# Keys and first attention as one program, and another order of TensorE's work between the FFN and the query stage

### What is the reference?

```python
def L0_xattn(xq, ctx):            # 8 heads of 64 along the last axis
    q, k, v = proj(Wq, bq, xq), proj(Wk, bk, ctx), proj(Wv, bv, ctx)
    p = softmax(q_heads @ k_heads.T / 8)        # 64 x 64 for each head
    return proj(Wo, bo, p @ v_heads)

def L0_ffn(x):                    # quantised: int4 rows in, ternary weights
    g, u = bitlinear(int4(x), w_gate), bitlinear(int4(x), w_up)
    return bitlinear(int8(u * relu(g) ** 2), w_down)

def L1_xattn(q, ctx):             # linear attention
    qh, kh = softmax(Wq @ q, over 64 of a head) / 8, softmax(Wk @ ctx, over 512)
    out = Wo @ ((kh @ vh.T) applied to qh) + bo
    return out / norm(out) * g * 8

x = x + L0_xattn(layernorm(x), ctx)
x = x + L0_ffn(layernorm(x))
x = x + L1_xattn(layernorm(x), ctx)
x = x + L1_ffn(layernorm(x))      # a projection and experts
```

### What does the change do?

`key_side` becomes a class whose parts for each engine are called at the head of the parts of `attention0`, in one block. SyncE loads the first attention's two context tiles in the key stage, into the key stage's own two context buffers, which now live on; the negated means are formed there too, and xn gets room at the end of the weight ring. On TensorE the last gathering product of the last tile stands behind the first projections, and its products with `wv_wo` behind the first value projections. SyncE waits for the last M before its loop of later loads. In the query stage psX and psF change banks, so that psX shares one with the down product of tile 14 and psF with that of tile 15; the first two slots are written out in a new order, with eight idle products, and the down product of tile 15 stands behind the first `turn`. The FFN's residual sums and row statistics of the last three tiles come in other slots.

```diff
-def key_side(nc, a, k):
-    with ExitStack() as ctx:
-        s = Scope(nc, ctx, "keys")
+class KeySide:
+    def __init__(self, nc, a, k, s, near):
...
-        block = s.block()
...
-        @block.sync
-        def _(sp):
+        def on_sync(sp):
...
+                if t == TILES - 2:
+                    for i in range(2):
+                        sp.wait_ge(lo_ok, TILES - 1 + i)
+                        load_context0(sp, a, k, i)
             sp.wait_ge(two_in, 16 * 8)
...
                     if c == 1 and t == TILES - 1:
                         begin_x(dve)
                         end_x(dve)
+                        dve.tensor_scalar(k.nmean0[:, :], k.mv[:, :, 0], -1.0, None, ALU.mult).then_inc(k.nmean0_ok, 1)
...
+        def tensor_matrix(pe, t):
+            pe.wait_ge(gT_ok, t + 1)
+            wait(pe, M_ok, t)
+            if t == CAST - 1:
+                pe.wait_ge(inv_ok, 1)
+            for n in range(HEADS):
+                mm = pe.matmul(chunk(psM, n // 2)[HALF[n % 2], :], gT[:, n * D:(n + 1) * D], k.wv_wo[:, n, :],
+                               start=True, stop=True)
+            mm.then_inc(m_ps, 1)
...
-            for t in range(TILES + 1):
+            for t in range(TILES):
                 for c in range(NC):
                     if t + 1 + (c + 1) // NC < TILES:
                         keys(t + 1 + (c + 1) // NC, (c + 1) % NC)
-                    if t < TILES:
-                        turn(t, c, 0)
-                        turn(t, c, 1)
-                    if c > 0 and t < TILES:
+                    turn(t, c, 0)
+                    turn(t, c, 1)
+                    if c > 0:
                         gather(t, c - 1)
                     if c == 0 and t > 0:
                         gather(t - 1, NC - 1)
                     if c == 2 and t > 0:
-                        matrix(t - 1)
+                        tensor_matrix(pe, t - 1)
...
+            return gather
...
-def attention0(nc, a, k):
+def keys_and_attention0(nc, a, k, key):
...
-            load_context0(sp, a, k, 0)
-            load_context0(sp, a, k, 1)
+            key.on_sync(sp)
+            sp.wait_ge(key.M_ok, TILES)
             for i in range(TILES):
                 if i >= 2:
                     sp.wait_ge(v_ps, i - 1)
                     load_context0(sp, a, k, i)
...
+            key.on_gpsimd(pool)
             pool.wait_ge(nmean_ok, 1)
             normed(0)
             normed(1)
...
-            dve.tensor_scalar(nmean[:, :], k.mv[:, :, 0], -1.0, None, ALU.mult).then_inc(nmean_ok, 1)
+            key.on_vector(dve)
             dve.wait_ge(nmean_ok, 1)
+            dve.wait_ge(key.two_in, 16 * 8)
...
+            key.on_scalar(act)
+            act.wait_ge(key.two_in, 16 * 8)
             heads(0)
             values(0)
...
+            gather = key.on_tensor(pe)
+            pe.wait_ge(key.row_ok, 10)
             projections(0)
+            gather(TILES - 1, NC - 1)
             values(0)
+            key.tensor_matrix(pe, TILES - 1)
             for i in range(TILES + 1):
                 if i < TILES:
                     scores(i)
+                if i == 1:
+                    pe.wait_ge(key.M_ok, TILES)
...
-        r1 = [s.sb(f"r1{n}", [P, L])[:, :] for n in range(3)]
+        r1 = [k.cf[0][:, :], k.cf[1][:, :], s.sb("r12", [P, L])[:, :]]
...
+        psX = s.ps("psX", [P, 2, 512])
         psF = s.ps("psF", [P, 512])
-        psX = s.ps("psX", [P, 2, 512])
...
-        DOWN = {0: TILES - 2, 3: TILES - 1}
-        RESULT = {0: TILES - 3, 1: TILES - 2, 3: TILES - 1}
+        RESULT = {0: TILES - 3, 2: TILES - 2, 4: TILES - 1}
+        ROW_STATS = {5: TILES - 3, 6: TILES - 2, 8: TILES - 1}
...
-                if g - 1 in RESULT:
-                    row_stats(RESULT[g - 1])
+                if g in ROW_STATS:
+                    row_stats(ROW_STATS[g])
...
                 if g == 0:
-                    pe.wait_ge(ff.x_ok, TILES)
+                    pe.wait_ge(ff.x_ok, TILES - 1)
...
+                    if t == 0:
+                        pe.wait_ge(ff.x_ok, TILES)
                     pe.wait_ge(qT_ok, NC * t + NC)
...
-            for g in range(LAST):
+            queries(0)
+            queries(1)
+            idle_products(pe, k, psX[:, 0, :], 4)
+            shift(0)
+            fold(0)
+            down(TILES - 2)
+            shift(1)
+            for g in range(2, LAST):
                 t, c = g // NC, g % NC
                 if is_slot(g):
                     queries(g)
                 if is_slot(g - 1):
                     fold(g - 1)
-                if g in DOWN:
-                    down(DOWN[g])
+                if g == 2:
+                    idle_products(pe, k, psX[:, 0, :], 4)
                 if is_slot(g - 3):
                     turn(g - 3)
+                if g == 3:
+                    down(TILES - 1)
...
+        room = k.ring[:, :, :].rearrange("p u f -> p (u f)")[:, RING * FF - 2 * L:]
+        k.xn0 = [room[:, p * L:(p + 1) * L] for p in range(2)]
...
-                    c = Scope(nc, ctx_c, "all")
-                    k.cf = [c.sb(f"cf{p}", [P, L]) for p in range(2)]
-                    key_side(nc, a, k)
+                k.cf = k.ctx_n = [w.sb(f"cf{p}", [P, L]) for p in range(2)]
+                with ExitStack() as ctx_k:
+                    key = KeySide(nc, a, k, Scope(nc, ctx_k, "keys"), Scope(nc, ctx_w, "key"))
...
-                attention0(nc, a, k)
+                keys_and_attention0(nc, a, k, key)
```

More of the change, by code:

```diff
@@ L371, in key_side @@
         (hi_ok, lo_ok, csT_in, cT_ok, k_ps, mk_ok, ek_ok, t_ps, eT_act, eT_dve, g_ps, gT_ok, m_ps, rl_ok,
-         M_ok) = (s.sem(n) for n in (
+         M_ok) = (near.sem(n) for n in (
              "hi_ok lo_ok csT_in cT_ok k_ps mk_ok ek_ok t_ps eT_act eT_dve g_ps gT_ok m_ps rl_ok M_ok").split())
-        wa_act, wa_dve, sum_ok, sum_ps, inv_ok, pad_ok, round_ok, clip_ok, cast_ok, st_ok, mv_ok = (s.sem(n) for n in (
+        wa_act, wa_dve, sum_ok, sum_ps, inv_ok, pad_ok, round_ok, clip_ok, cast_ok, st_ok, mv_ok = (near.sem(n) for n in (
             "wa_act wa_dve sum_ok sum_ps inv_ok pad_ok round_ok clip_ok cast_ok st_ok mv_ok").split())
-        turn_in = [s.sem(f"turn_in{p}") for p in range(2)]
-        zero_ok, ident_ok, const_ok, wk_in, wq_in, vo_in, two_in, w_ps, wkhi_ok, w_ok, row_ok = (s.sem(n) for n in (
+        turn_in = [near.sem(f"turn_in{p}") for p in range(2)]
+        zero_ok, ident_ok, const_ok, wk_in, wq_in, vo_in, two_in, w_ps, wkhi_ok, w_ok, row_ok = (near.sem(n) for n in (
             "zero_ok ident_ok const_ok wk_in wq_in vo_in two_in w_ps wkhi_ok w_ok row_ok").split())
@@ L500, in _, with on_gpsimd @@
             sp.wait_ge(turn_in[1], turned_by(UNITS - 1))
-        @block.gpsimd
-        def _(pool):
+        def on_gpsimd(pool):
             def high(t):
@@ L551, in _, with on_vector @@
                     joined(t + 1)
-        @block.vector
-        def _(dve):
+        def on_vector(dve):
             def low(t):
@@ L700, in _, with on_scalar @@
                         end_x(dve)
-        @block.scalar
-        def _(act):
+                        dve.tensor_scalar(k.nmean0[:, :], k.mv[:, :, 0], -1.0, None, ALU.mult).then_inc(k.nmean0_ok, 1)
+        def on_scalar(act):
             def exponentials(t, c):
@@ L745, in _, with on_tensor @@
                         act_x(act)
-        @block.tensor
-        def _(pe):
+        def tensor_matrix(pe, t):
[7 more added lines that the diff above has]
+            mm.then_inc(m_ps, 1)
+        def on_tensor(pe):
             def keys(t, c):
@@ L781, in gather @@
                 mm.then_inc(g_ps, 1)
[L783 to L791, removed]
             def turned_keys():
@@ L858, in _ @@
                         pe.matmul(psM[:, 0:3], k.ones32[:, :], asum[:, :], start=True, stop=True).then_inc(sum_ps, 1)
+            return gather
+        self.on_sync, self.on_gpsimd, self.on_vector, self.on_scalar, self.on_tensor = (
+            on_sync, on_gpsimd, on_vector, on_scalar, on_tensor)
+        self.tensor_matrix, self.M_ok, self.two_in, self.row_ok = tensor_matrix, M_ok, two_in, row_ok
 def load_context0(sp, a, k, i):
@@ L864, in load_context0 @@
     sp.dma_start(k.ctx_n[i % 2][:, :], nat[i]).then_inc(k.ctx_in[i % 2], 16)
-def attention0(nc, a, k):
+def keys_and_attention0(nc, a, k, key):
     with ExitStack() as ctx:
         s = Scope(nc, ctx, "att0")
-        k.ctx_n = [s.sb(f"ctx_n{p}", [P, L]) for p in range(2)]
         late = k.late = Shared()
@@ L877, in attention0 @@
         ctx_n, ctx_in = k.ctx_n, k.ctx_in
-        nmean = s.sb("nmean", [P, TILES])
-        xn = [s.sb(f"xn{p}", [P, L]) for p in range(2)]
+        nmean, nmean_ok = k.nmean0, k.nmean0_ok
+        xn = k.xn0
         qk = s.sb("qk", [P, 2, 2, NC, D])
@@ L894, in attention0 @@
         psWO = s.ps("psWO", [P, 2, 512])
-        (nmean_ok, xn_ok, qk_ps, qk_ok, v_ps, v_ok, s_ps, mx_ok, sh_ok, ex_ok, sm_ok, rs_ok, pn_ok, w_ps, wp_ok, o_ps, x_ok,
```

(13 more changed lines are left out.)

### What does the profiler show before the change?

One profiled execution on the slowest core, in us unless ns is written; L12 is line 12 of the kernel. 1 busy time (PEld: TensorE's weight loads), 2 busy tenths in 40 slices (PEclk: granted clock), 3 DMA queues, 4 the chain that ended last, 5 costly groups with the idle time before them and its releaser, 6 DMA issues. The chain is left out here.

```text
span 725.5 us, 17708 instructions
## 1 busy us (share of the span) xinstructions
PE 670.4 (92%) x6640; PEld 341.2 (47%) x6640; DVE 578.4 (80%) x957; ACT 486.1 (67%) x869; POOL 371.8 (51%) x360
## 2 busy tenths in 40 slices
PE   6999999999978778799999969999999999987997
PEld 2454545454545556444444424444444444433643
DVE  7888888989736678589999858888889889867355
ACT  4878766767526666577677626888888888865340
POOL 3010129677414675332112347888888888743234
PEclk9999999999999999999999989999999999999999
DMA  7367967978323322023424210000000000026506
GB/s 206 101 151 179 261 229 157 225 169 183 61 82 102 77 70 77 10 54 64 83 56 82 54 34 1 1 0 1 1 1 2 1 1 2 1 44 109 83 1 231
DMA packets 109495, 58.90 MB, mean 81 GB/s; under 512 B 93860, under 2 KB 93860, under 8 KB 109412
## 3 DMA queue, kind: packets, MB, share of 16 engines
q1 hardware_dynamic: 108660, 57.25, 33.6%
q10 hardware_dynamic: 752, 0.52, 0.3%
HBM read 32.00 MB, written 4.19 MB: 50 GB/s over the span
## 5 line engine op out<-in xcount | busy, mean ns | idle before, releaser
L1473 POOL TENSOR_TENSOR query_qn<-query_eq,query_rq 128x1024 f32<-128x1024 f32 x64 | 121.9, 1905 | 35.9 <-DVE query_rq L1391 34.1
L709 ACT ACTIVATE keys_ek<-keys_psK,keys_mk 128x512 f32<-128x512 f32 x128 | 86.8, 683 | 37.8 <-DVE keys_mk L564 36.3
L1382 DVE TENSOR_REDUCE query_mq<-query_psQ 128x16 bf16<-128x1024 f32 x64 | 76.5, 1195 | 26.1 <-PE query_psQ L1572 26.1
L564 DVE TENSOR_REDUCE keys_mk<-keys_psK 128x2 f32<-128x1024 f32 x64 | 77.7, 1217 | 7.3 <-PE keys_psK L756 6.9
L1388 DVE TENSOR_REDUCE query_lq<-query_eq 128x16 f32<-128x1024 f32 x64 | 77.3, 1208 | 1.3 <-ACT query_eq L1493 0.5
L1493 ACT ACTIVATE query_eq<-query_psQ 128x1024 f32<-128x1024 f32 x64 | 65.7, 1026 | 16.1 <-PE query_psQ L1586 15.0
L1597 PE MATMUL query_psX<-all_ident,query_qn 128*128 128x128 f32 x512 | 69.9, 279 | 1.9 <-DVE all_x_res L1210 0.9
L767 PE MATMUL keys_psT<-all_ident,keys_ek 128*128 128x128 f32 x512 | 69.9, 280 | 0.0
L779 PE MATMUL keys_psG<-keys_eT,keys_cT 128*64 128x512 f32 x256 | 69.0, 617 | 1.0 <-issue 0.9
L1500 ACT ACTIVATE query_qT<-query_psX 128x1024 f32<-128x1024 f32 x64 | 65.7, 1027 | 4.2 <-PE query_psX L1597 4.2
L767 PEld LDWEIGHTS keys_psT<-all_ident,keys_ek 128*128 128x128 f32 x512 | 54.8, 141 | 27.8 <-issue 20.4
(11 more groups left out here) (275 smaller groups left out, 1386.7 us busy)
## 6 DMA issues: line engine op xcount, KB each, us to landing
all_ring<-in_L_ffn_w_down_dram SPq DMA_DIRECT2D x8, 688.0 KB, 4.9
all_ring<-in_L_ffn_w_gate_dram SPq DMA_DIRECT2D x10, 512.0 KB, 4.7
all_ring<-in_L_ffn_w_up_dram SPq DMA_DIRECT2D x10, 512.0 KB, 4.1
all_x_res<-in_x_dram SPq DMA_DIRECT2D x4, 1024.0 KB, 7.4
att_ctx_n<-in_ctx_dram SPq DMA_DIRECT2D x16, 256.0 KB, 3.1
out_dram<-all_x_res SPq DMA_DIRECT2D x16, 256.0 KB, 2.2
all_cf<-in_ctx_dram SPq DMA_DIRECT2D x15, 256.0 KB, 5.3
att_w_nat<-in_L_ffn_W_dram SPq DMA_DIRECT2D x4, 256.0 KB, 4.3
```

The costliest lines, as they stand in the source:

```text
L564: dve.tensor_reduce(mk[:, c, :], psK[c % 2][:, :, :], X, ALU.max, negate=True).then_inc(mk_ok, 1)
L709: act.activation(ek[t % 2][b][:, c, :], psK[c % 2][:, b, :], ACT.Exp, bias=mk[:, c, b:b + 1], accum_out=le[t % 2][:, b, c:c + 1]).then_inc ...
L1382: dve.tensor_reduce(mq[g % 2][:, :, 0:HEADS], psQ[g % 2][:, :, :].rearrange("p b (h d) -> p b h d", d=D), X, ALU.max, negate=True).then_in ...
L1473: pool.tensor_tensor(qn[m % 2][:, :, :], eq[m % 3][:, :, :], rq[m % 2][:, :].unsqueeze(2).broadcast_to([P, 2 * HEADS, D]), ALU.mult).then_ ...
```

### What were the times without the change?

| | us |
|---|---|
| median of 3 runs | 727.68 (726.74 to 729.57) |
| the profiled execution's own time | 727.28 |
| its span in the profile | 725.5 |
| PE, matrix products, busy | 670.4 (92%) |
| DVE, VectorE, busy | 578.4 (80%) |
| ACT, ScalarE, busy | 486.1 (67%) |
| POOL, GpSimd, busy | 371.8 (51%) |

### What happened to the run time?

Run time went down by 1.3%.

| | before | after |
|---|---|---|
| median | 727.21 us (726.43 to 729.57, 4 runs) | 718.37 us (715.61 to 721.26, 4 runs) |
| ratio, 95% interval | | 0.9873 (0.985 to 0.9896) |
| profiled execution, its span | 727.28, 725.5 us | 715.61, 713.8 us |
| PE busy | 670.4 us (92%) | 666.6 us (93%) |
| DVE busy | 578.4 us (80%) | 577.5 us (81%) |

The change is faster by 8.8 us, 1.3%.

The account below looks back on a forecast made before the run. The prediction took both places to be bound by chains, not throughput. Gains of 3.5 us between keys and attention and 4.8 between FFN and queries made 8.3, reaching the end whole: 719.4 us, between 715.5 and 723.5.

Parts of the forecast that it names:

- the term of the first seam: Between keys and attention: an early start 5.4 us earlier, less 1.9 given back, leaves a gain of 3.5 us.
- that of the second: Between FFN and queries: gains of 4.4 and about 2.2 us, less 1.8 for row statistics, net 4.8 us.
- The early start: Between keys and attention: with load and normed rows early, the first copy of q and k ends at 212.3, 5.4 earlier.
- what comes back: Early attention: third context tile issued near 217.1 behind the same weights, though wanted 5.4 us earlier; 1.9 us taken off.
- The mechanism: Start of queries: transpose and fold ahead of tile 14's down product remove nearly all of VectorE's 5.13 us hole, 4.4.
- that clock: Start of queries: both down products still run slowly ahead of the chain, taking back 3.4 us and more of the gain.
- From slot 1 to slot 4: Query stage: of 13.38 us between these maxima about 2.2 goes, with the second down product behind the first turn.
- The row statistics: Query stage: moved from idle time into full slots of VectorE, they cost 1.8 us.
- The strongest way to the other side: Rival: third context tile 7.4 us late instead of 1.9, both down products slow; time 728.3 us. No separate chance given.

### Why was the prediction right, and which of its terms were wrong?

**The main cause of the result.** The kernel went from 727.2 to 718.4 us (ratio 0.9873, 0.985 to 0.9896) because of the new order and banks at the start of the query stage: with that part alone on the old kernel it took 719.24 against 727.06 us (ratio 0.9905, 0.9874 to 0.9936), and from the first query slot's maximum to the fifth's it takes 12.39 us instead of 20.39. The forecast was 719.4 us, 8.3 faster. That its sum came out near the measured 8.8 is in part luck: the term of the first seam, between keys and attention, was too large (3.5, in the trace about 2), and that of the second, between FFN and queries, too small (4.8, in the trace 8.0).

**The first seam: predicted 5.4 less 1.9, measured about 6 less 4.** The early start was sized well: ScalarE's first copy of q and k ends at 211.5, predicted 212.3. The step that failed is what comes back. The prediction saw that SyncE would issue the third context tile at about the old time, 217.1 (it was 217.59), but took off only 1.9 us. Between the second and third copies the kernel lost 4.35 us (8.51 instead of 4.16; 7.8 to 8.6 in the five profiled kernels that share this order of loads). Two things were mis-sized: the tile was wanted earlier than reckoned, as the second copy was already 6.8 us ahead, and TensorE waited for it until 220.97; and after its rests its products ran at the lower clock, 1.13 us for 32 instead of 0.69 or 0.70. With the third context tile issued at 212.70, ahead of the weights, the loss shrank by 2.5 us; of the 1.8 left, 1.0 went with the slow products and 0.8 lay ahead of them, where TensorE waited 0.57 us for GpSimd's work on the first tile. Another 1.0 went between the fourth and the last copy (64.10 instead of 63.09 us), for which no run shows the cause. Net of the first seam, the last tile of the attention began 1.8 us earlier, not 3.5; with the first seam alone the kernel took 726.07 against 727.06 us, ratio 0.9987 (0.9964 to 1.0009), which does not tell it from no change.

**The second seam: predicted 4.8, measured 8.0.** The mechanism was right: TensorE's transpose of slot 0's maxima stood behind tile 14's down product, which waited for its operand, and VectorE had nothing to do for 5.13 us. Put ahead, it let slot 1's maximum follow slot 0's after 1.79 instead of 7.01 us; predicted was a gain of 4.4, measured 5.2. With that down product put back ahead of the transpose and all else new, 3.5 of that was lost again, and the kernel took 720.21 us; the other 1.7 is the down product's own time, 2.55 instead of 4.24 us. TensorE rested 2.31 us ahead of it before, and 1.32 in that run. The prediction named that clock only as a risk. From slot 1 to slot 4 it expected 2.2 and 2.8 was measured, 2.55 of it between slots 3 and 4. There the order of the first turn and tile 15's down product is worth nothing: with it put back the 2.55 us stayed. The trace before shows the turn waiting 0.93 us for the last residual sum, a wait that the new banks removed, and that down product taking 3.33 us instead of 2.54; neither was changed alone.

**The row statistics: predicted to cost 1.8, measured 0.** This is the term of the second seam that was plainly wrong. They do stand in full slots of VectorE, and the lead over the kernel before falls from 10.3 us at slot 5 to 9.1 at slot 7. But from slot 8 on TensorE, with the output products in its slots, sets the pace (VectorE waits for its products at slot 8, 1.25 us before and 0.40 after), and the lead is 10.1 us again: slot 4 to slot 8 takes 12.78 us, before 12.76. A cost on an engine was charged to the end without asking which engine is the slowest a few slots later.

**The strongest way to the other side.** The prediction's strongest rival, at 728.3 us, had the context tile 7.4 us late and both down products slow. TensorE waited 2.4 us for the tile, with 4.35 lost in all, and the down products ran at the full clock. The idle products were not needed for that: without them the kernel took 718.13 us, and the down product of tile 14 still 2.55.

On the clock, a rest of 2.31 us stood ahead of the slow down product, and the granted clock from 205 to 230 us, around the first seam, was 0.93 before and 0.86 after; both are mixtures of 1.2 and 2.4 GHz. The Trainium skill says in "TensorE: Matmul & The Clock Gate", section "What's actually happening", that the slow state is the default, and activity lifts it. The traces agree so far as slow products stand behind rests in both seams. The length of one rest does not settle it here: behind 1.32 us a down product ran at the full clock, and behind rests of 1.16 and 0.57 us the third tile's bias products of the changed kernel ran at the lower one.

### What carries over to other kernels?

When two stages are joined so that the second starts earlier, follow every load that its first tiles need: one that stays where it was in its issuing engine's queue takes the lead back, here 2.5 us for one context tile behind eight loads that could come later (with them two tiles later the kernel took 713.89 us). Ahead of an operand that is still in flight, put the small instructions that another engine waits for; a transpose of 0.23 us behind a down product put the next slot back by 3.5 us. Price work moved to a busy engine by the slots behind it: if another engine sets the pace there, the cost is given back.

### What did the runs show of the hardware?

TensorE's slow stretches fall in other places from one profiled execution to the next, in code that is the same. The tail from the last query maximum to the end took 89.3 to 91.4 us in the eight profiled kernels; 91.4 was the one with a granted clock of 0.89 over 16 us of it, the next, 90.7, had 0.94 and 0.95 in two such stretches, and the others 1.00 there. At the start of the FFN (290 to 310 us) two of the eight had 0.91 and the others 1.00. Both of the two have the changed first part, as do four of the others, so whether the change plays a part in it is open. Marks a few microseconds apart repeat far better: slot 0's to slot 4's maximum took 12.39 us in four of the profiled kernels. So an effect of 2 us is read from such marks, where four executions of one kernel spread from 715.6 to 721.3.
